# Attention and a channel mix on one core: shift rows by two subtractions and one transfer, norms and casts on GpSimd, the PV blocks of a group in one run

### What is the reference?

```python
mod = (_silu(L0_c) @ L0_wmod).reshape(L0_c.shape[0], 6, 1, -1)
sa, ca, ga, sb, cb, gb = (mod[:, 0], mod[:, 1], mod[:, 2], mod[:, 3], mod[:, 4], mod[:, 5])
...
h = _layernorm(x, axis=-1) * (1 + ca) + sa
x = x + ga * _L0_attn_ref(h, L0_attn_Wq, L0_attn_Wk, L0_attn_Wv, L0_attn_Wo)
h = _layernorm(x, axis=-1) * (1 + cb) + sb
x = x + gb * _L0_ffn_ref(h, L0_ffn_W_r, L0_ffn_W_k, L0_ffn_W_v, L0_ffn_mu_r, L0_ffn_mu_k)
...
# attention: 16 heads, q and k of 16 channels, v of 16 channels
scores = (jnp.einsum('bhnd,bhmd->bhnm', q_r, k_r) + jnp.einsum('bhnd,bhmd->bhnm', q_i, k_i)) / jnp.sqrt(jnp.float32(hd))
scores = jnp.where(causal[None, None], scores, -jnp.inf)
probs = jax.nn.softmax(scores, axis=-1)
...
# channel mix
x_prev = jnp.concatenate([jnp.zeros((B, 1, C), x.dtype), x[:, :-1, :]], axis=1)
xr = mu_r * x + (1.0 - mu_r) * x_prev
xk = mu_k * x + (1.0 - mu_k) * x_prev
r = jax.nn.sigmoid(jnp.einsum('btc,dc->btd', xr, W_r))
k = jnp.einsum('btc,dc->btd', xk, W_k)
out = r * jnp.einsum('btc,dc->btd', jnp.square(jax.nn.relu(k)), W_v)
```

### What was edited?

Three things change together. First, the shift rows: the row maxima are written straight into a float32 tile `shift`; its parts are the upper halves of float32 words, read through a bfloat16 view, and the two rests are two subtractions on GpSimd in place of five operations. The rows now carry the positive maximum, and the k stack holds minus ones. One transfer writes all three rows in place of three, and the transpose that feeds it stands at slot 4 of every group. Second, work moves to GpSimd: the casts of the middle parts of q and k and the copy of `hT` from ScalarE, and the two norms' applications from VectorE; the token shift of the channel mix is one subtraction on GpSimd in place of two scaled copies on ScalarE. Third, the four PV blocks of a group, which stood at slots 7 to 10 with score units between them, are issued together at slot 8. Several spare units change places, the output projection is issued in two halves two slots apart, and one more iteration is written out ahead of the loop.

```diff
-BF16_ONES = 1.0 + 0x3F80 / 2.0 ** 23
+BF16_MINUS_ONES = -(1.0 + 0xBF80 / 2.0 ** 23)
...
-    "V1": (0, 1, -1), "HT": (0, 3, 1), "MT0": (0, 6, -1), "H2T": (0, 6, -2),
-    "KT": (1, 0, -2), "R": (1, 1, -2), "Q0": (1, 4, 1), "MT1": (1, 5, 0), "K0": (1, 11, 1),
-    "KV": (2, 0, -2), "V0": (2, 3, 0), "Q1": (2, 5, 1), "MT2": (2, 5, 0), "K1": (2, 11, 1),
-    "OB0": (3, 2, -1), "MT3": (3, 5, 0), "OB1": (3, 6, -1), "WO": (3, 8, -1),
+    "V1": (0, 1, -1), "MT0": (0, 4, -1), "HT": (0, 8, 1), "V0": (0, 10, 0), "H2T": (0, 11, -2),
+    "MT1": (1, 4, 0), "Q0": (1, 5, 1), "KT": (1, 8, -2), "K0": (1, 11, 1),
+    "R": (2, 0, -2), "Q1": (2, 3, 1), "MT2": (2, 4, 0), "KV": (2, 8, -2), "K1": (2, 11, 1),
+    "OB0": (3, 2, -1), "MT3": (3, 4, 0), "OB1": (3, 6, -1), "WO": (3, 8, -1),
...
-PV_SLOT = 7
+PV_AT = {8: (0, 3, 1, 2)}
...
+PV_ORDER = (0, 3, 1, 2)
...
-MASKS_FIRST = (1, 0, 1, 1)
...
-READ_LAG = {'Q0': 2, 'K0': 1, 'Q1': 2, 'K1': 1, 'KV': 1, 'WO': 1}
-
-NORM_X = (3, (2, 6, 7, 10, 12))
-NORM_1 = (10, (2, 3))
-MIX_START = (8, 9)
-MIX_END = (9, 11)
-COPY_HT = 0
-MID_LAG = 3
-MID_AT = {divmod(g * SLOTS + slot + MID_LAG, SLOTS): u
-          for u, (g, slot, _) in SPARE.items() if u in ("Q0", "K0", "Q1", "K1")}
+MASKS_FIRST = 1
+
+READ_LAG = {'Q0': 2, 'K0': 1, 'Q1': 2, 'K1': 1, 'KV': 1, 'WO': 3}
+WO_SECOND = 2
+
+NORM_X = (3, (2, 6, 7))
+NORM_1 = 12
+MIX_END = (6, 9)
 
 P1_BLOCKS = (((3, 0),), ((2, 0),), ((0, 0), (1, P)))
-LOOP_FIRST, LAG = 2, 2
...
+        shift = sb("shift", [P, 2, P])
...
+        minus_mean = sb("minus_mean", [P, TT])
         rstd = sb("rstd", [P, 2, TT])
         denom_inv = sb("denom_inv", [P, TT, GH])
+
+        GQ = GH * TT
+        shift_upper = shift[:, :, :].rearrange("p b n -> p (b n)").bitcast(BF16).rearrange(
+            "p (b n w) -> p b n w", b=2, w=2)[:, :, :, 1]
...
+            return min(max(t - LOOP_FIRST, 0), LOOP_END - LOOP_FIRST)
...
-                n = GH * TT
-                for i in range(PARTS):
-                    sp.dma_start(q_stack[STACK + i:STACK + i + 1, pg, :, :].rearrange("o h (q n) -> o (h q) n", n=P),
-                                 shift_T[i * n:(i + 1) * n, pg % 2, :]).then_inc(shift_loaded[pg], 16)
+                sp.dma_start(q_stack[STACK:SHIFTED, pg, :, :].rearrange("i h (q n) -> i (h q) n", n=P),
+                             shift_T[:, pg % 2, :]
+                             ).then_inc(shift_loaded[pg], 16)
...
-                    if g == 2 and works(t - 2):
+                    if g == 3 and works(t - 2):
...
+                if kb == PV_ORDER[0]:
...
-                pe.wait_ge(masked, TT * (STEPS * (tv + db) + pg) + kb + 1)
+                pe.wait_ge(masked, TT * (STEPS * (tv + db) + pg) + PV_ORDER.index(kb) + 1)
...
                                             rhs=probs[:, pg % 2, h, KB[kb]:KB[kb + 1]],
-                                            start=kb == 0, stop=kb == TT - 1)
-                if kb == TT - 1:
+                                            start=kb == PV_ORDER[0], stop=kb == PV_ORDER[-1])
+                if kb == PV_ORDER[-1]:
                     last.then_inc(po_ready, 1)
...
-                    last = nc.tensor.transpose(ps[0:PARTS * GH * TT, 0:P // 2].bitcast(BF16),
-                                               shift[:, pg % 2, :, :], ident_b[:, :])
+                    last = nc.tensor.transpose(ps[:, 0:P // 2].bitcast(BF16), shift_upper[:, pg % 2, :],
+                                               ident_b[:, :])
...
-                    pe.wait_ge(read["OB1"], b1)
-                    pe.wait_ge(wo_gated_done, b1)
-                    for i in range(TT):
+                    if tiles[0] == 0:
+                        pe.wait_ge(read["OB1"], b1)
+                        pe.wait_ge(wo_gated_done, b1)
+                    for i in tiles:
...
-                            spare_unit(u, t, tv)
+                            spare_unit(u, t, tv, range(TT // 2) if u == "WO" else range(TT))
+                        if slot >= WO_SECOND and "WO" in spare_at(g, slot - WO_SECOND, t):
+                            spare_unit("WO", t, tv, range(TT // 2, TT))
...
-                        if PV_SLOT <= slot < PV_SLOT + TT:
-                            pv_block(t, tv, g, slot - PV_SLOT)
+                        for kb in PV_AT.get(slot, ()):
+                            pv_block(t, tv, g, kb)
...
-            def mixture_start(t, tv, i):
-                if i == 1:
-                    act.wait_ge(read["H2T"], tv - 1)
-                    if t == LAG:
-                        act.wait_ge(s_zero, 2)
-                if works(t - 3):
-                    act.wait_ge(mixed_done, 2 * (tv - 2) - i)
-                nc.scalar.activation(shift_tmp[:, i, :], h2T[:, 0:N], ACT.Copy, scale=mu_not[:, i:i + 1]
-                                     ).then_inc(mixture_half, 1)
-
-            def copy_hT(t, tv):
-                act.wait_ge(read["HT"], tv + 1)
-                if works(t - 1):
-                    act.wait_ge(ready["V1"], tv)
-                nc.scalar.copy(hT_v[:, :], hT[:, :]).then_inc(hTv_done, 1)
...
-            def mid_part(t, tv, u):
-                i, half = (0 if u[0] == "Q" else 1), int(u[1])
-                act.wait_ge(read[u], tv + 2)
-                nc.scalar.copy(parts[:, i, half, 1, :], rest[:, i, :]).then_inc(mid_done[u], 1)
-
...
-                        if g == 0 and slot == COPY_HT and works(t):
-                            copy_hT(t, tv)
                         if slot > 0:
...
-                        if (g, slot) in MID_AT and t > FIRST and works(t + 1):
-                            mid_part(t, tv, MID_AT[g, slot])
-                        if g == 0 and slot in MIX_START and works(t - 2):
-                            mixture_start(t, tv, 1 - MIX_START.index(slot))
...
-                    gg = STEPS * t + g - 1
-                    dve.wait_ge(shift_ready, STEPS * tv + g - 1)
+                    u = f"MT{(g - 1) % STEPS}"
+                    dve.wait_ge(ready[u], tv + (1 if g > 1 else 0))
...
+                        op0=ALU.add, op1=ALU.max, accum_out=shift[:, g % 2, h * TT + qb:h * TT + qb + 1])
                 last.then_inc(max_done, 1)
...
+            def mixture_step(b1):
+
+                dve.wait_ge(read["H2T"], b1)
+                nc.vector.tensor_tensor(step[:, :], h2T[:, 1:1 + N], h2T[:, 0:N], ALU.subtract
+                                        ).then_inc(step_done, 1)
+
             def mixture_end(t, tv, i):
 
-                dve.wait_ge(mixture_half, 2 * (tv - 1) - i)
+                dve.wait_ge(step_done, tv - 1)
+                if t == LAG:
+                    dve.wait_ge(s_w, 16)
                 if works(t - 3):
                     dve.wait_ge(ready["KT" if i else "R"], tv - 2)
-                nc.vector.scalar_tensor_tensor(out=mixed[:, i, :], in0=h2T[:, 1:1 + N],
-                                               scalar=mu[:, i:i + 1], in1=shift_tmp[:, i, :],
-                                               op0=ALU.mult, op1=ALU.add).then_inc(mixed_done, 1)
+                nc.vector.scalar_tensor_tensor(out=mixed[:, i, :], in0=step[:, :], scalar=mu[:, i:i + 1],
+                                               in1=h2T[:, 0:N], op0=ALU.mult, op1=ALU.add
+                                               ).then_inc(mixed_done, 1)
...
+                                if works(t + 1):
+                                    dve.wait_ge(norm_done, tv + 2)
                                 norm_aggr(0)
-                            if slot == NORM_X[1][3]:
-                                if works(t + 1):
-                                    dve.wait_ge(ready["HT"], tv + 2)
-                                norm_apply(x_in, x_norm, 0, norm_done, tv + 3, range(0, 2))
-                            if slot == NORM_X[1][4]:
-                                norm_apply(x_in, x_norm, 0, norm_done, tv + 3, range(2, TT))
-                        if g == 0 and works(t - 2):
-                            if slot == NORM_1[1][0]:
-                                if works(t - 3):
-                                    dve.wait_ge(ready["H2T"], tv - 2)
-                                norm_apply(x1, x1_norm, 1, x1_norm_done, tv - 1, range(0, 2))
-                            if slot == NORM_1[1][1]:
-                                norm_apply(x1, x1_norm, 1, x1_norm_done, tv - 1, range(2, TT))
-                            if slot in MIX_END:
-                                mixture_end(t, tv, 1 - MIX_END.index(slot))
...
+                        if g == 1 and slot in MIX_END and works(t - 2):
+                            mixture_end(t, tv, 1 - MIX_END.index(slot))
...
-                        if g == STEPS - 1 and slot == NORM_1[0] and works(t - 1):
+                        if g == STEPS - 1 and slot == NORM_1 and works(t - 1):
+                            if works(t - 2):
+                                dve.wait_ge(x1_norm_done, tv - 1)
                             norm_aggr(1)
...
@@ -940,24 +917,17 @@
                 b = pg % 2
```

(158 more changed lines are left out.)

5 lines of the change are left out of this document (removed).

### Where does the old version spend its time?

One profiled execution on the slowest core, in us unless ns is written; L12 is line 12 of the kernel. 1 busy time (PEld: TensorE's weight loads), 2 busy tenths in 40 slices (PEclk: granted clock), 3 DMA queues, 4 the chain that ended last, 5 costly groups with the idle time before them and its releaser, 6 DMA issues. The chain is left out here.

```text
span 455.7 us, 9639 instructions
## 1 busy us (share of the span) xinstructions
PE 401.2 (88%) x2844; PEld 204.7 (45%) x2844; DVE 339.7 (75%) x1360; ACT 292.1 (64%) x606; POOL 203.2 (45%) x395
## 2 busy tenths in 40 slices
PE   4878869999899989998999899998999899988725
PEld 3523325444445454545454454554454545443323
DVE  4588766888898869888988888888888688861132
ACT  1424736776687748784978568776878486768321
POOL 6502343454545643554456455464456335425310
PEclk9957888999899989999999989999999899999985
DMA  4384452346322562255324722266325622100000
GB/s 144 92 186 137 165 198 99 105 149 206 130 97 94 187 226 87 95 194 204 103 100 161 232 105 93 93 208 221 103 70 177 231 88 84 58 3 26 23 1 24
DMA packets 48728, 56.96 MB, mean 125 GB/s; under 512 B 5688, under 2 KB 42552, under 8 KB 48696
## 3 DMA queue, kind: packets, MB, share of 16 engines
q1 hardware_dynamic: 48216, 56.19, 37.3%
q10 hardware_dynamic: 480, 0.39, 0.6%
HBM read 28.91 MB, written 25.69 MB: 120 GB/s over the span
## 5 line engine op out<-in xcount | busy, mean ns | idle before, releaser
L798 DVE CUSTOM_DVE_ANT_0 sq<-sq,causal 128x512 f32<-128x512 f32 (+3 forms) x512 | 241.1, 513 | 57.2 <-PE sq L449 55.4
L587 ACT ACTIVATE probs<-st 128x384 f32<-128x384 f32 (+1 forms) x384 | 197.2, 529 | 94.2 <-PE st L426 91.2
L426 PE MATMUL st<-q_stack,k_stack 99*128 99x512 bf16 (+3 forms) x512 | 138.3, 312 | 22.0 <-DMA q_stack<-shift_T 13.3
L449 PE MATMUL sq<-k_stack,q_stack 96*128 96x512 bf16 (+3 forms) x512 | 138.8, 315 | 6.7 <-ACT gates L593 4.0
L426 PEld LDWEIGHTS st<-q_stack,k_stack 99*128 99x128 bf16 x512 | 43.3, 99 | 122.5 <-ACT probs L587 78.7
L965 POOL TENSOR_SCALAR_AFFINE_SELECT probs<-probs 128x512 f32<-128x512 f32 x128 | 77.8, 635 | 41.6 <-PEq L553 41.6
L464 PE MATMUL po<-probs,v_ones 128*32 128x512 f32 (+3 forms) x1024 | 94.8, 444 | 0.9 <-POOL probs L965 0.9
L798 DVE DVE_READ_ACCUMULATOR2_ANT max_row<- 128x1 f32 x512 | 73.6, 144 | 0.0
L449 PEld LDWEIGHTS sq<-k_stack,q_stack 96*128 96x128 bf16 x512 | 46.2, 101 | 34.9 <-DVE max_row L798 14.8
L980 POOL TENSOR_TENSOR parts<-rest,parts 128x512 bf16<-128x512 f32 x32 | 37.0, 1157 | 33.9 <-ACT parts L695 33.9
L944 POOL TENSOR_SCALAR shift<-max_row 128x16 bf16<-128x16 f32 x32 | 8.3, 260 | 74.9 <-PEq L559 74.3
(11 more groups left out here) (90 smaller groups left out, 400.3 us busy)
## 6 DMA issues: line engine op xcount, KB each, us to landing
stacks_dram<-parts SPq DMA_DIRECT2D x30, 384.0 KB, 3.3
q_stack<-stacks_dram SPq DMA_DIRECT2D x30, 384.0 KB
k_stack<-stacks_dram SPq DMA_DIRECT2D x30, 384.0 KB
stacks_dram<-parts SPq DMA_DIRECT2D x30, 256.0 KB, 3.9
stacks_dram<-parts SPq DMA_DIRECT2D x30, 128.0 KB, 4.2
x_in<-in_x_dram SPq DMA_DIRECT2D x8, 256.0 KB, 2.8
x_res<-in_x_dram SPq DMA_DIRECT2D x8, 256.0 KB, 2.8
out_dram<-y SPq DMA_DIRECT2D x8, 256.0 KB, 2.7
```

Source lines behind the costliest of these rows:

```text
L426: last = nc.tensor.matmul(ps[:, at:at + N - kb * P], lhsT=k_stack[0:SHIFTED, pg, h, kb * P:(kb + 1) * P], rhs=q_stack[0:SHIFTED, pg, h, kb ...
L449: last = nc.tensor.matmul(ps[:, at:end], lhsT=q_stack[0:STACK, g, h, qb * P:(qb + 1) * P], rhs=k_stack[0:STACK, g, h, 0:(qb + 1) * P], sta ...
L587: nc.scalar.activation(probs[:, pg % 2, h, lo:hi], st_bank[slot % ST][:, 0:hi - lo], ACT.Exp, scale=SCALE).then_inc(exp_done, 1)
L798: last = nc.vector.tensor_tensor_reduce(out=row, in0=row, in1=causal[:, N - (qb + 1) * P:N], scale=1.0, scalar=LOWEST, op0=ALU.add, op1=AL ...
```

### How fast was the old version?

| | |
|---|---|
| measured time, median of 3 runs | 453.25 us (451.74 to 459.58) |
| profiled execution: its own time, its span | 457.4 us, 455.7 us |
| TensorE matmul busy (share of the span) | 401.2 us (88%) |
| TensorE weight load busy | 204.7 us (45%) |
| VectorE busy | 339.7 us (75%) |
| ScalarE busy | 292.1 us (64%) |
| GpSimd busy | 203.2 us (45%) |
| mean granted TensorE clock | 0.938 of full speed |

### Faster or slower?

New time over old: 1.0402, so slower.

The changed kernel took 472.73 us (median of 4 runs, 467.08 to 475.12) against 453.1 us (451.74 to 459.58) before: slower, ratio 1.0402 with a 95% interval of 1.0276 to 1.0529. (The ratios here are those of the measurement record; the quotients of the medians differ from them by up to 0.4%.) An execution more than 1.5% above the fastest of its kernel counts as slow and is included in the medians: without it the changed kernel's is 471.54 us. The profiled execution took 467.08 us and was the fastest of its four, while the profiled one of before took 457.4 us, above all but one of the timed ones, so the two traces show only about half of the 19.6 us between the medians.

A forecast was written before the change was run, and what follows sets the result against it. TensorE, busy 48.17 of 50 us, was taken as the bound. From 453.25 us, joined PV blocks take 18 and shift rows 3, and dry score pipelines give back 3: about 435 us, range 425 to 449.

The forecast's parts named there:

- TensorE is the bound, so what is taken off it shortens the loop: Steady loop: TensorE, busy 48.17 of 50 us, sets the time; removing its work shortens the loop if other engines keep up.
- A separate block costs 0.22 us, one run saves 0.66 us a group: PV blocks on TensorE: joining four saves three separate costs, 21 us over 32 groups, counted as 18 us.
- The long run gives back about 3 us: Score pipelines during the joined PV blocks: both run dry, with two and three banks of lead, costing about 3 us.
- The shift rows, earlier and in one transfer, bring 3 us: TensorE's wait for the shift rows: earlier rows in one transfer take some 3 us off 13.3 us.
- VectorE and ScalarE lose work, which only gives slack: VectorE and ScalarE: they lose casts, copies and norms, giving slack only; no time was counted for it.
- The strongest way to the other side, 467 us: Masks after slot 8 from GpSimd's eight passes, or starved engines: TensorE waits 1 us a group; all slower outcomes 0.07.
- its price in the forecast: GpSimd's added work: eight more passes of 512 columns an item at about 1.16 us each, 9 us.

### Why was the prediction wrong?

The prediction was 435 us, in a range of 425 to 449, with 0.76 for faster by over 2%. Measured were 472.7 us.

**The main cause.** The four PV blocks of a group in one run leave TensorE without a score matmul for 2.36 us, for 3.4 us with the spare unit ahead of it, and for some 4.3 us where that unit itself waits for an operand. VectorE and ScalarE, which take the scores, have three and two banks of lead; they empty them and stand still, 2.35 and 3.18 us in the hole shown by the trace at 194 us, 54.2 us for VectorE from 100 to 350 us against 30.3 us before. Where TensorE has no other work it gives the three pairs of score units of a head in 1.1 us (0.44, 0.33 and 0.33), but VectorE takes 1.75 us for its three and ScalarE 1.52, so the score slots without a filler run at VectorE's and ScalarE's pace, and what these two lost in the hole isn't made up (this last step is argued from the times, not tried by itself). Cutting that one run into a piece of 1.07 and one of 1.50 us, two slots apart, and changing nothing else, gave 444.4 us in place of 472.7, with 32.7 us of waiting on VectorE. In the kernel before, which took 453.8 us, the run added alone made 467.2 us, and the same work in two runs 451.2 us.

**TensorE is the bound, so what is taken off it shortens the loop.** This was the step that failed. TensorE was busy for 48.17 us of 50, but VectorE for 42.13 and ScalarE for 37.85, and they were fed evenly because PV blocks and score units took turns. A busy share says how much slack there is, not how long a hole it covers. An estimate from the traces would have shown it for VectorE: its own work is 41.2 us an item in the kernel before (210.27 us busy from 100 to 350 us, at 48.94 us an item) and 38.6 us in the changed one (191.66 us, at 50.29), and four standstills of 2.35 us add 9.4 us. That makes 50.6 and 48.0 us, where the forecast wanted 46.3 (48.94 less four times 0.66). Measured were 49.97 us an item with the run alone and 50.29 in the changed kernel. TensorE's own work did shrink (401.2 us busy before, 386.1 after), and the time rose.

**A separate block costs 0.22 us, one run saves 0.66 us a group.** The forecast took three separate blocks fewer a group as 21 us, 18 of them in the steady part. The price was right in size and the gain was given back whole. The run took the 2.36 us, and two pieces took 0.21 us more than one. With four blocks apart the changed kernel took 462.1 us, with two pieces 444.4: 17.7 us for the two blocks fewer, which were priced at 14.
**The long run gives back about 3 us.** That was the forecast's price for VectorE and ScalarE running dry, and the term that was mis-sized; it was worked out from no row. Put alone into the kernel before, the run was to bring 18 us less 3; the kernel took 13 us more, so the run gave back about 31 (an estimate, since the 18 is one).

**The shift rows, earlier and in one transfer, bring 3 us.** Right: alone they brought 4.9 us (ratio 0.988), and TensorE's wait for them over the span fell from 13.3 to 3.5 us in the changed kernel.

**VectorE and ScalarE lose work, which only gives slack.** The work went, but reads and statistics of the moved units came to stand in piles at the border of the first group, and that costs by itself. ScalarE's timeline of the kernel after shows one:

```profile
223.53 0.94 ACT L588 ACTIVATE probs<-st 128x384 f32<-128x384 f32 x2
224.36 0.58 ACT L670 COPY v_ones<-spare 128x512 f32<-128x512 f32 x1
224.83 0.60 ACT L620 COPY out_t<-po 128x512 f32<-128x512 f32 x1
225.31 0.81 ACT L636 ACTIVATE h2T<-spare,mod_T 128x512 f32<-128x512 f32 x1
225.98 1.54 ACT L588 ACTIVATE probs<-st 128x512 f32<-128x512 f32 x3
```

Three reads stand ahead of the next exponential, and TensorE then waits 1.34 us. VectorE has the other pile, the sum, four statistics and four closings of the second norm between two maxima, and TensorE waits 1.14 us for it. The two waits as TensorE's timeline has them:

```profile
215.60 0.39 PE L446 MATMUL sq<-k_stack,q_stack 96*128 96x512 bf16 x1 [1.14 <-DVE shift L771]
...
226.66 0.34 PE L423 MATMUL st<-q_stack,k_stack 99*128 99x256 bf16 x2 [1.34 <-ACT probs L588]
```

With the PV blocks apart, mending these two places (H2T, the transpose of the second norm's result, two slots later; the output projection undivided and its norm closed at slot 10) took the kernel from 462.1 to 445.3 us. The piles are still in the kernel with two pieces (TensorE waits 1.34 us for an exponential at 220.99 us), which takes 444.4 us; both mends together were not tried. Each engine took its work in the order of issue; the Trainium skill, "TensorE: Matmul & The Clock Gate", section "Architectural detail: the array is 16× 32×32, not 1× 128×128", says the same of ScalarE and VectorE, strict first in, first out.

**The strongest way to the other side, 467 us.** The forecast named as its rival that GpSimd's eight new passes an item make the masks late, or that starved engines can't catch up, at 1 us a group. Its time was close by luck, since the 1 us was worked out for neither reason, and its first reason was wrong: masks did not come late. GpSimd waited 62.3 us from 100 to 350 us for the signal that it may mask, and TensorE never for a mask. The second reason, starved engines that can't catch up, is what happened, but all ways to a slower kernel together had a chance of 0.07.

**What stays open.** How the 28 us between one run and two pieces split between the run's length, the spare unit beside it and the waits of that unit is only roughly known: at slot 9, parted from the unit, the run took 464.5 us. At slot 8 the units KT (the key product of the channel mix) and WO (the output projection) also wait for what VectorE and ScalarE have to deliver, and in the kernel with two runs these waits are not there. KT's, in TensorE's timeline:

```profile
230.96 0.33 PE L446 MATMUL sq<-k_stack,q_stack 96*128 96x128 bf16 x2
231.97 1.12 PE L526 MATMUL spare<-mixed,w_rest 128*128 128x512 f32 x2 [0.68 <-DVE mixed L789]
233.03 2.36 PE L461 MATMUL po<-probs,v_ones 128*32 128x512 f32 x32
235.32 0.39 PE L423 MATMUL st<-q_stack,k_stack 99*128 99x512 bf16 x1
```

Why two runs gave the kernel before only 3.7 us was not tried further. And the two profiled executions differ by 9.7 us, the medians by 19.6; the trace explains the first.

### What carries over to other kernels?

When one engine feeds two others through a few banks, its filler work has to stand between the feeding units, in short pieces: price a reordering by the longest hole it makes against banks times the consumer's time per bank, and not by the producer's busy time. Here VectorE's three banks hold 1.75 us of its work and ScalarE's two hold 1.0 us (two thirds of 1.52). A piece of 1.50 us fits the first and not the second, and the kernels with it are the faster ones; 2.36 us fits neither. VectorE, the busier of the two, seems to be the one that counts, but lengths between 1.50 and 2.36 us were not tried. Joining pieces to save fixed costs is worth it up to such a length; here two pieces beat both four and one. When reads and statistics move to new slots, look for the slot border at which one in-order engine gets three of them in a row.

### What did the runs show of the hardware that was not expected?

GpSimd was cheaper than its price in the forecast: a cast of 512 columns from float32 to bfloat16 took 0.61 us and a plain copy 0.62 us, against the 1.16 us of the subtraction with two inputs from which they were priced. A norm's application took 1.75 us, after 1.05 us for a power of four columns.

VectorE's `mixed` pass, with two inputs from SBUF, took 745 to 753 ns in the kernel before and 746 to 1194 ns (median 848) in the one after; with the shift rows alone changed it kept to 745 to 753 ns. Two long ones that were looked at stand beside a GpSimd pass with two inputs: 0.95 us at 230.97 us, with one of 0.46 us that began at 230.91, and in the kernel with two runs 1.47 us at 228.51 us, with one of 1.17 us that began at 228.26. The Trainium skill, "GPSIMD Engine Reference", section "Key points", says that GpSimd shares its SBUF interfaces with VectorE and that instructions with two SBUF inputs contend. The trace agrees. Sixteen such passes at 0.1 us are 1.6 us and decide nothing here.
